# A two-layer tower on one core: 64-column causal masks, regrouped score pieces and a new task order in the expert stage, and a first-layer gate with its matrix as weights

### What does this kernel compute?

```python
# first layer, feed-forward: top-1 of 8 experts
H = gelu(xf @ W1 + b1)                                # 256 wide
probs = softmax(H @ Wg + bg)
assign = argmax(probs)
out = sum over e of where(assign == e, probs[:, e:e + 1] * (H @ Wd[e] + bd[e]), 0.0)

# second layer, feed-forward (expert stage): 4 heads, 4 experts, d = 16
sx = einsum('bsh,ndh->bnsd', x, hl_w) + hl_b
q = einsum('bnsd,neod->bneso', sx, wq)
k = einsum('bnsd,nod->bnso', sx, wk)
v = einsum('bnsd,nod->bnso', sx, wv)
causal = where(tril(ones((s, s))), 0.0, -inf)
scores = einsum('bnesd,bntd->bnest', q, k) * d ** 0.5 + causal
att = softmax(scores)
qkv = einsum('bnest,bntd->bnesd', att, v)
# then a softmax gate over the experts, a layer norm, a small MLP and a second gate
```

### What was edited?

In the expert stage each diagonal tile still gets two mask matmuls, but both now cover 64 columns; a row of the helper matrices `id2` carries the mask value to the rows that the wide product reached before. The pieces of a max task now all have one width within a bank (128, 256 or 512 columns), and one VectorE reduction reads the bank: 9 reductions per expert and head where there were 11. The number of pieces rises from 12 to 14. `mp`, which holds the partial maxima, gets a third slot per row, so the last reduction reads 96 values where it read 64. `F_ORDER`, `F_SUM_AT`, the places of the `x`, `s` and `v` tasks and the steps at which the gate's small operations run are new.

In the first layer the gate matrix (128 x 8 for each half of the hidden width) is the weight, and the hidden activations stream as 512-column products, four to a batch, into four groups of partitions of one bank. ScalarE copies that bank to SBUF, four TensorE transposes turn it, and VectorE handles both batches of a pair with one set of operations: 11 small ones per pair where there were 22.

```diff
-    k.id2 = sb("id2", [P, 2, P], BF16)
-    k.mask_q = sb("mask_q", [P, 2, P], BF16)
-    k.mask_k = sb("mask_k", [P, 2, P], BF16)
+    k.id2 = sb("id2", [P, 4, P], BF16)
+    k.mask_q = sb("mask_q", [P, 2, C], BF16)
+    k.mask_k = sb("mask_k", [P, 2, C], BF16)
...
+    def row_of_each_half(t, row, fill):
+        for half in (0, C):
+            link(pool.affine_select(out=t, in_=t, pattern=[[0, C]], compare_op=ALU.not_equal, fill=fill,
+                                    base=-half - row, channel_multiplier=1))
     link(pool.memset(k.id2[:], 0.0))
     for base in (0, -C):
-        for t in (k.id2[:, 0, 0:C], k.id2[:, 1, C:P]):
+        for t in (k.id2[:, 0, 0:C], k.id2[:, 1, C:P], k.id2[:, 2, C:P], k.id2[:, 3, 0:C]):
             link(pool.affine_select(out=t, in_=t, pattern=[[-1, C]], compare_op=ALU.not_equal, fill=1.0,
                                     base=base, channel_multiplier=1))
-    corner(k.mask_q[:, 0, 0:C], 1, BIG)
-    link(pool.memset(k.mask_q[:, 0, C:P], BIG))
-    corner(k.mask_q[:, 1, 0:C], 1, BIG)
-    corner(k.mask_k[:, 0, 0:C], -1, BIG)
-    link(pool.memset(k.mask_k[:, 1, 0:C], BIG))
-    corner(k.mask_k[:, 1, C:P], -1, BIG)
+    row_of_each_half(k.id2[:, 2, C:P], C - 1, 0.0)
+    row_of_each_half(k.id2[:, 2, 0:C], C - 1, 1.0)
+    row_of_each_half(k.id2[:, 3, 0:C], 0, 0.0)
+    row_of_each_half(k.id2[:, 3, C:P], 0, 1.0)
+    for x in range(2):
+        corner(k.mask_q[:, x], 1, BIG)
+        corner(k.mask_k[:, x], -1, BIG)
+    row_of_each_half(k.mask_q[:, 1], C - 1, BIG)
+    row_of_each_half(k.mask_k[:, 0], 0, BIG)
...
+                def gates(pair):
+                    done("gate", pair * 2 + 2)
+                    act.activation(gT[:], ps[6], ACT.Copy).then_inc(E["gT"], 1)
...
+                    if n == 1 and front is None:
+                        gates(back)
...
+                            if j == 0 and back is not None:
+                                gates(back)
...
-                        for j in range(2):
-                            done("lg", back * 2 + j + 1)
-                            act.activation(eg[:, j], lg[:, j], ACT.Exp).then_inc(E["eg"], 1)
+                        done("lg", back + 1)
+                        act.activation(eg[:], lg[:], ACT.Exp).then_inc(E["eg"], 1)
...
-                    for t in range(T):
-                        for c in range(2):
-                            last = pe.matmul(ps[6 + j][:, t * EXPERTS:(t + 1) * EXPERTS], lhsT=hT[:, j, c, t * P:(t + 1) * P],
-                                             rhs=k.wg[:, c], start=(c == 0 and t == 0), stop=(c == 1), skip_group_check=True)
+                    for c in range(2):
+                        for half in range(2):
+                            at = 32 * (2 * j + half)
+                            last = pe.matmul(ps[6][at:at + EXPERTS], lhsT=k.wg[:, c],
+                                             rhs=hT[:, j, c, half * HALF:(half + 1) * HALF],
+                                             start=(c == 0), stop=(c == 1), skip_group_check=True)
                     last.then_inc(E["gate"], 1)
+                def gates_turn(pair):
+                    done("gT", pair + 1)
+                    for t in range(4):
+                        last = pe.transpose(ps[7][:, t * P:(t + 1) * P], gT[:, t * P:(t + 1) * P], k.ident[:])
+                    last.then_inc(E["gturn"], 1)
...
-                    if n < 2:
-                        done("lg", pair * 2 + n + 1)
+                    if n == 0:
+                        done("gT", pair + 1)
+                    elif n == 1:
+                        done("lg", pair + 1)
...
+                    if n == 2 and back is not None:
+                        gates_turn(back)
...
-                def chosen(link, pair, j):
-                    b = pair * 2 + j
-                    w, l, g = wsel[:, j], lg[:, j], g1[:, j]
-                    done("gate", b + 1)
-                    link(dve.tensor_tensor(l, ps[6 + j][:, 0:T * EXPERTS].rearrange("p (t e) -> p t e", t=T),
-                                           rows(k.bg[:], T), ALU.add))
-                    link(dve.tensor_reduce(g[:, 0], l, X, ALU.max))
-                    link(dve.tensor_tensor(w, l, wide(g[:, 0], EXPERTS), ALU.is_equal))
-                    dve.tensor_tensor(l, l, wide(g[:, 0], EXPERTS), ALU.subtract).then_inc(E["lg"], 1)
-                    link(dve.tensor_tensor(w, w, rows(k.rank[:], T), ALU.mult))
-                    link(dve.tensor_reduce(g[:, 1], w, X, ALU.max))
-                    link(dve.tensor_tensor(w, w, wide(g[:, 1], EXPERTS), ALU.is_equal))
-                def weighed(link, pair, j):
-                    b = pair * 2 + j
-                    w, e, g = wsel[:, j], eg[:, j], g1[:, j]
-                    done("eg", b + 1)
-                    link(dve.tensor_reduce(g[:, 2], e, X, ALU.add))
-                    link(dve.reciprocal(g[:, 3], g[:, 2]))
-                    link(dve.tensor_tensor(e, e, wide(g[:, 3], EXPERTS), ALU.mult))
+                def chosen(link, pair):
+                    w, l = wsel[:].rearrange("p j t e -> p (j t) e"), lg[:].rearrange("p j t e -> p (j t) e")
+                    done("gturn", pair + 1)
+                    link(dve.tensor_tensor(lg[:].rearrange("p j (a t) e -> p (j a) t e", a=2),
+                                           ps[7].rearrange("p (t q x) -> p q t x", t=4, x=32)[:, :, :, 0:EXPERTS],
+                                           k.bg[:].unsqueeze(1).unsqueeze(1).to_broadcast([P, 4, 4, EXPERTS]), ALU.add))
+                    link(dve.tensor_reduce(g1[:, 0], l, X, ALU.max))
+                    link(dve.tensor_tensor(w, l, wide(g1[:, 0], EXPERTS), ALU.is_equal))
+                    dve.tensor_tensor(l, l, wide(g1[:, 0], EXPERTS), ALU.subtract).then_inc(E["lg"], 1)
+                    link(dve.tensor_tensor(w, w, rows(k.rank[:], 2 * T), ALU.mult))
+                    link(dve.tensor_reduce(g1[:, 1], w, X, ALU.max))
+                    link(dve.tensor_tensor(w, w, wide(g1[:, 1], EXPERTS), ALU.is_equal))
+                def weighed(link, pair):
+                    w, e = wsel[:].rearrange("p j t e -> p (j t) e"), eg[:].rearrange("p j t e -> p (j t) e")
+                    done("eg", pair + 1)
+                    link(dve.tensor_reduce(g1[:, 2], e, X, ALU.add))
+                    link(dve.reciprocal(g1[:, 3], g1[:, 2]))
+                    link(dve.tensor_tensor(e, e, wide(g1[:, 3], EXPERTS), ALU.mult))
...
-F_SUM_AT = (3, 6, 6, 8, 10, 11, 13, 15, 16, 17)
-F_PIECES = (
-    ((0, 0, 128, 0), (2, 0, 384, 128)),
-    ((3, 0, 512, 0),),
-    ((1, 0, 256, 0), (5, 512, 256, 256)),
-    ((4, 0, 512, 0),),
-    ((4, 512, 128, 0), (6, 512, 384, 128)),
-    ((5, 0, 512, 0),),
-    ((6, 0, 512, 0),),
-    ((7, 0, 512, 0),),
-    ((7, 512, 512, 0),),
-)
+F_SUM_AT = (3, 6, 6, 9, 10, 11, 13, 15, 16, 17)
+F_PIECES = (((0, 0, 128, 0), (2, 256, 128, 128), (4, 512, 128, 256), (6, 768, 128, 384)), ((1, 0, 256, 0), (2, 0, 256, 256)), ((6, 0, 512, 0),), ((5, 0, 512, 0),), ((3, 0, 512, 0),), ((7, 0, 512, 0),), ((4, 0, 512, 0),), ((5, 512, 256, 0), (6, 512, 256, 256)), ((7, 512, 512, 0),))
...
-F_ORDER = ('SM', '0S1', '0S1', 'MSV', 'SM', 'SM', 'SMV', 'MS', 'SMV', 'MS', 'MSV', 'MSV', 'MS', 'SMV', '01S', 'SMV', 'MSV', 'SMV')
+F_ORDER = ('MS', '0S1', '0S1', 'MSV', 'SM', 'SM', 'SMV', 'SM', '0S1', 'MVS', 'MSV', 'MSV', 'MS', '0S1V', 'MS', 'SMV', 'MSV', 'MSV')
...
-F_EXTRA = {1: (('k', 2, 0),), 2: (('q', 2, 0),), 5: (('out', -1, 0),), 8: (('q', 2, 1),), 10: (('x', 0, 0), ('s', 0, 0), ('s', 0, 1)), 13: (('v', 0, 0),)}
+F_EXTRA = {1: (('k', 2, 0),), 2: (('q', 2, 0),), 5: (('out', -1, 0),), 8: (('q', 2, 1), ('x', 0, 0), ('s', 0, 0), ('s', 0, 1)), 10: (('v', 0, 0),)}
...
-        mp = sb("f_mp", [P, 2, 32, 2], F32)
+        mp = sb("f_mp", [P, 2, 32, 3], F32)
...
-                                if part == 8:
+                                if part == 7:
                                     logits(m, n2)
-                                if part == 17:
+                                if part == 12:
                                     mixture(m, i * 2 + x // 4 - (x % 4 == 0), n2)
...
-                            if x % 2 == 0 and u == 14:
+                            if x % 2 == 0 and u == 12:
...
                         if diagonal:
                             for r in heads:
-                                pe.matmul(bank_of(j + r)[:, col + nk - P:col + nk], lhsT=k.id2[halves(r), 0],
-                                          rhs=k.mask_q[halves(r), 0], start=False, stop=False, skip_group_check=True)
+                                pe.matmul(bank_of(j + r)[:, col + nk - P:col + nk - C], lhsT=k.id2[halves(r), 0],
+                                          rhs=k.mask_q[halves(r), 0], start=False, stop=True, skip_group_check=True)
                             for r in heads:
-                                last = pe.matmul(bank_of(j + r)[:, col + nk - C:col + nk], lhsT=k.id2[halves(r), 1],
```

(58 more changed lines are left out.)

### What did one profiled run look like?

How to read it: one execution, slowest core, us unless ns; L and a number is a source line. 1 busy time by engine, 2 the same in 40 slices (tenths; PEclk the granted TensorE clock), 3 DMA queues, 4 the chain that set the end, 5 groups by cost and what they waited for, 6 DMA issues and landing times. The chain is left out here.

```text
span 5363.8 us, 122278 instructions
## 1 busy us (share of the span) xinstructions
PE 4898.8 (91%) x41817; PEld 2236.0 (42%) x41847; DVE 3805.6 (71%) x6984; ACT 3162.5 (59%) x3388; POOL 2187.5 (41%) x2110
## 2 busy tenths in 40 slices
PE   5888887999999999999999979999999999999965
PEld 3444443333333333333333334444444444444433
DVE  5566665666666666666666658888888888888878
ACT  1222221566666666666666627777777777777754
POOL 2122214333333332333333325665565556565556
PEclk8878878899999999999999969999999999999976
DMA  4111110000000000000000000000000000000001
GB/s 109 32 47 31 47 31 0 1 2 2 2 2 2 2 2 2 2 2 1 2 2 2 1 1 2 3 3 3 3 3 2 3 3 3 3 2 3 3 5 28
DMA packets 43526, 52.90 MB, mean 10 GB/s; under 512 B 33164, under 2 KB 33295, under 8 KB 42896
## 3 DMA queue, kind: packets, MB, share of 16 engines
q1 hardware_dynamic: 39160, 44.34, 3.2%
q10 hardware_dynamic: 3736, 0.38, 0.1%
HBM read 39.70 MB, written 4.19 MB: 8 GB/s over the span
## 5 line engine op out<-in xcount | busy, mean ns | idle before, releaser
L1553 DVE TENSOR_REDUCE a_mp<-psum 128x1 f32<-128x512 f32 x2072 | 1324.3, 685 | 684.5 <-PE psum L1430 677.2
L2218 DVE TENSOR_REDUCE f_mp<-psum 128x1 f32<-128x512 f32 (+2 forms) x2614 | 1344.2, 574 | 197.4 <-PE psum L2066 144.8
L2016 ACT ACTIVATE f_prob<-psum,escale_f 128x1024 f32<-128x1024 f32 x1152 | 1241.8, 1112 | 278.4 <-PE psum L2134 147.4
L1398 ACT ACTIVATE a_prob<-psum,escale 128x1024 f32<-128x1024 f32 x1024 | 1087.8, 1111 | 536.0 <-PE psum L1479 535.8
L1487 PE MATMUL psum<-a_prob,a_v 128*64 128x512 f32 x4104 | 997.5, 607 | 0.0
L2056 PE MATMUL psum<-f_kf,f_qf 64*128 64x512 f16 (+3 forms) x3138 | 674.2, 332 | 54.6 <-DVE f_mp L2218 50.0
L1904 POOL TENSOR_SCALAR f_hi<-f_raw,part 128x512 f16<-128x512 f32 x320 | 501.0, 1566 | 486.4 <-ACT f_raw L1981 486.4
L2147 PE MATMUL psum<-f_prob,f_vh 128*32 128x512 f32 (+3 forms) x6144 | 614.7, 495 | 3.1
L1318 POOL TENSOR_TENSOR a_u<-a_og,a_inv 128x512 f32<-128x512 f32 x129 | 134.6, 1043 | 1165.8 <-DVE a_inv L1568 1165.8
L2126 PE MATMUL psum<-f_qf,f_kf 64*128 64x512 f16 (+3 forms) x3074 | 512.2, 329 | 31.1 <-issue 12.0
L1487 PEld LDWEIGHTS psum<-a_prob,a_v 128*64 128x64 f32 x4104 | 249.7, 136 | 507.4 <-issue 502.1
(11 more groups left out here) (425 smaller groups left out, 7331.0 us busy)
## 6 DMA issues: line engine op xcount, KB each, us to landing
idx<-in_itok_BS_dram SPq DMA_DIRECT2D x36, 512.0 KB, 6.2
idx<-in_itok_BS_dram SPq DMA_DIRECT2D x54, 256.0 KB, 7.3
idx<-in_x_dram SPq DMA_DIRECT2D x18, 256.0 KB, 3.8
a_qh<-a_rowT SPq DMA_DIRECT2D x258, 1.0 KB
out_dram<-h SPq DMA_DIRECT2D x16, 256.0 KB, 2.6
f_qf<-f_rowT SPq DMA_DIRECT2D x130, 4.0 KB, 1.8
wd<-in_L_ffn_Wd_dram SPq DMA_DIRECT2D x2, 256.0 KB
aw<-in_L_attn_WQ_dram SPq DMA_DIRECT2D x2, 128.0 KB
```

The lines of the kernel that those rows point to most:

```text
L1398: act.activation(prob[:, part], k.psum[:, pair:pair + 2].rearrange("p b n -> p (b n)"), ACT.Exp, scale=k.escale[:]).then_inc(s.read, 1)
L1553: dve.tensor_reduce(mp[:, tg % 2, t + 4 * r, c:c + 1], bank_of(j + r), X, ALU.max)\
L2016: act.activation(prob[:, u % NPF], k.psum[:, pair:pair + 2], ACT.Exp, scale=k.escale_f[:])\
L2218: ins = dve.tensor_reduce(side[:, at:at + 1], bank_of(j + r)[:, col:col + nk], X, ALU.max)
```

### What were the times without the change?

| | before |
|---|---|
| median of 3 runs | 5362.7 us |
| lowest, highest | 5359.76, 5366.95 us |
| the profiled execution's own time | 5365.49 us |
| its span | 5363.8 us |
| mean granted TensorE clock | 0.936 |

### Did it help?

Faster: a run takes 2.7% less time than it did.

The changed kernel takes 5215.2 us (median of 4 runs, 5214.0 to 5216.1), against 5361.2 us for the kernel before in the same comparison: a ratio of 0.9729 with a 95% interval of 0.9712 to 0.9746. That is 146 us less, where 95 had been forecast, with a range down to 5215 us.

A forecast was written before the change was run, and what follows sets the result against it. The prediction took TensorE to bound the expert stage, with VectorE close behind. Masks 55, reductions 10 and first layer 30 made 95 us less, so 5268 us, between 5215 and 5325.

The forecast's parts named there:

- 55 for the masks: Expert stage: halving the width of 32 mask pairs per round takes 0.027 us off each, 55 us over 64 rounds.
- 10 for the pieces: Expert stage: evenly split reductions save VectorE 73 us in all, of which 10 us count through shorter bank waits.
- 30 for the first layer: First layer: the new gate saves 4 us per pair, 32 us for 8 pairs, of which 30 count.
- all on the engine that sets the pace: Expert stage: TensorE bounds the kernel, so all 55 us taken off its mask products count.
- 73 us in all: Expert stage: reductions of 546 + 283 ns become 687 ns, saving VectorE 1.1 us per round, 73 us in all.
- VectorE is second, so count a seventh: Expert stage: VectorE comes behind TensorE, so only 10 of its 73 us saved were counted.
- a risk of 128 more: Expert stage: the new order might add a 2 us wait per round for a bank or exponential, 128 us, giving about 5396.
- its slower example: First layer: one old gate product was taken to hold TensorE for 6.7 us.
- a gain of 3 us per batch: First layer: streaming the hidden activations through the gate takes about 3 us less per batch, before the transposes.
- 1 to 2 per pair: First layer: the added transposes cost 1 to 2 us per pair, leaving a gain of 4 us per pair.
- my 3.7: First layer: a batch's four 512-column products take 3.7 us if the two column groups run side by side, otherwise 7.4.

### Why the sum was 51 us short, and why its parts did not match

**The outcome.** The changed kernel was 146 us faster. In the two traces 76 us of that lie in setup and first layer and 70 in the expert stage. Partial kernels split the 70: masks 21, regrouped pieces 21, new order 29. The largest single cause is the new gate of the first layer, which holds TensorE for 3.64 us per pair of batches where the old one held it for 11.05: with the new gate issued three times over, 49 of the 76 us were lost again. The forecast of 95 us had the direction right, but the 5215.2 us measured lie at the very edge of the range, 5215; its three terms were 55 for the masks, 10 for the pieces and 30 for the first layer, with nothing for the order. None of the three came out near its size. They missed in both directions, 34 us too much for the masks and 86 too little for the rest, so that the time still fell inside the range is in part luck.

**Masks: forecast 55, measured 21.** Two steps were off. The smaller one is the size: with the masks alone TensorE's busy time in the stage fell by 45 us, and by 37 where VectorE's reductions had been cut to a quarter of their columns. The step that failed was "all on the engine that sets the pace". With the masks alone the stage fell by 21 us only, and TensorE's idle time in 32 rounds rose from 44.0 to 56.2 us. In the changed kernel, putting the wide masks back cost no more than 8 us of the stage. TensorE was busy for 287 of 300 us and still did not set the pace everywhere. The Trainium skill, in "Perfetto Trace Analysis" under "Identifying the Most-Contended Engine", says that the busy share of matmuls is no good measure of how close a kernel is to TensorE's peak. The trace agrees: with the same matmuls and only VectorE's reductions shortened, TensorE's busy time in the stage fell from 1832 to 1756 us.

The idle time of TensorE's matmuls, every gap of the stage added up by what ended it, says who took the rest. With the masks alone it rose from 89 to 113 us: VectorE ended 12 us more of it, ScalarE 6 us more, and for 6 us more no releaser is found (releasers are inferred from semaphores). With VectorE's reductions cut to a quarter the narrow masks again gave only 20.7 us, and the idle time rose from 61 to 77 us; there ScalarE ended 21 us more, VectorE none, and 4 us less were without a releaser. So both engines took their part of what the masks gave, and where VectorE's waits had been removed, ScalarE's stood behind them.

Where in a round that happens is seen in its units. From the starts of all exponentials in the traces I worked out the mean time from each of the 18 exponentials of a round to the next, and behind the slash the time in it in which ScalarE sat idle (in us; a unit is one of these exponentials; all rounds, but for the intervals in which an activation table was loaded; "short reduct." is the kernel before with VectorE's reductions cut to a quarter of the columns):

```
unit           3          6          9          15         2          8          12         14         16
before         1.00/0.00  1.01/0.00  1.01/0.00  1.01/0.00  2.28/0.29  2.48/0.45  1.40/0.31  2.10/0.92  1.52/0.41
masks alone    1.00/0.00  1.01/0.00  1.01/0.00  1.01/0.00  2.31/0.32  2.54/0.51  1.32/0.22  2.00/0.84  1.41/0.30
short reduct.  1.00/0.00  1.01/0.00  1.01/0.00  1.01/0.00  2.04/0.05  2.10/0.08  1.40/0.31  1.75/0.57  1.52/0.41
```

In units 3, 6, 9 and 15 ScalarE runs one exponential behind another, with no gap to lose. In units 2 and 8, and for the larger part in 14, it is VectorE: they shrink when its reductions are shortened. Units 12 and 16 don't move then, and shrink with the masks: there TensorE's stream counts. ScalarE's row shows the first sort in one glance (the timeline of before; x3 exponentials in 3.34 us and no wait in front):

```profile
4006.95 1.11 ACT L2016 ACTIVATE f_prob<-psum,escale_f 128x1024 f32<-128x1024 f32 x1
4007.98 1.02 ACT L1981 ACTIVATE f_raw<-psum 128x1024 f32<-128x1024 f32 x1
4008.90 3.34 ACT L2016 ACTIVATE f_prob<-psum,escale_f 128x1024 f32<-128x1024 f32 x3
4013.28 0.73 ACT L1986 ACTIVATE f_og<-psum 128x672 f32<-128x672 f32 x1 [1.05 <-PE psum L2097]
```

In the 5 us up to 4012 TensorE issues seven mask pairs of 128 columns, and narrowing them cannot make ScalarE pass through its queue sooner. This account of the units is read from the traces; no run with shorter exponentials tested it.

**Pieces: forecast 10, measured 21.** The saving of VectorE was overrated. I had added durations, 546 + 283 against 687 ns, to 73 us in all. But the records of two reductions that follow each other overlap by 0.08 us, whatever their width, and splitting a bank adds an overlap too. The timeline of VectorE before, with four short ones that read two banks, and after, with four that read one bank each, split evenly (a row names the form of its first instruction):

```profile
4001.51 1.42 DVE L2218 TENSOR_REDUCE f_mp<-psum 128x1 f32<-128x128 f32 x4 [0.35 <-PE psum L2066]
```

```profile
4002.32 2.49 DVE L2231 TENSOR_REDUCE f_mp<-psum 128x4 f32<-128x512 f32 x4 [0.20 <-PE psum L2085]
```

After, they start 0.60 us apart, so two banks take 1.29 us. A set of two banks saves 0.13 us, not 0.28, and VectorE's busy time fell by 16.1 us in 32 rounds (806.7 to 790.6), 32 in 64. The step that failed is "VectorE is second, so count a seventh": the stage fell by 21 us where VectorE's busy time fell by 32. Why it gave that much stays open. TensorE also issues the new pieces in another sequence, and in this step its busy time in the stage fell by 33 us at the same number of columns (1787 to 1754), while its idle time rose by 12; no run parts the two. As a rate for VectorE's time in general a seventh was not bad: cutting the reductions to a quarter took 850 us off VectorE's busy time (1614 to 764) and 105 off the stage, an eighth.

**Order: forecast 0 and a risk of 128 more, measured -29.** With the old order put back in the changed kernel the stage was 28.6 us longer, at the same work. The new order cut the waits of TensorE's weight loads for unread banks from 170.5 to 143.9 us in 32 rounds, and the idle time of its matmuls in the stage from 125 to 77 us. The mechanism that I took for the strongest way to end slower was the largest gain of the stage. The step that failed was to give it no term in the sum.

**First layer: forecast 30, measured 76.** The mechanism was right and the size off, by two terms. First, I sized one gate product by its slower example, and the new form by the lower clock, and expected a gain of 3 us per batch, of which the transposes would take 1 to 2 per pair. In fact the two products of a pair held TensorE for 11.05 us and then for 3.64, which is 7.4 us per pair, or 59 for 8 pairs; the four 512-column products of a batch, in different column groups, took 1.82 us together, and not my 3.7, because TensorE was at its upper clock. The Trainium skill says, in "TensorE: Matmul & The Clock Gate" under "Why this matters for your kernels", that small-M matmuls whose outputs lie in different groups of 32 partitions run concurrently. By that rule a batch's four products cost about two, and the trace agrees: 1.82 us, where one f32 product of this width takes 0.96 to 1.06 us at this clock. The 1 to 2 us for the transposes weren't lost, because TensorE was waiting for VectorE there.

Second, I left out the clock. In nearly every pair of before the clock fell to 1.2 GHz after about 24 of the 32 passes of the first gate product (a pass is one instruction of TensorE; each of the 16 small f32 products takes two), and a pass took 213 ns from there on where it had taken 112. At the upper level the two products would have held TensorE for 7.2 us (an estimate, 64 passes of 112 ns), so 3.9 of their 11.05 us were the clock's. The first variance product behind the gate took 1.84 us, at 1.2 GHz; after, 1.06, at 2.4 GHz, and the mean granted clock of the first layer's pairs rose from 0.81 to 0.86. With the new gate issued three times TensorE was held for 10.5 us per pair again, 6.9 us more, or 55 for 8 pairs, yet the product behind kept 1.05 us, and of the 76 us only 49 were lost. For the remaining 27 two changes are left, the faster products behind and VectorE's operations (its busy time per pair fell from 65.5 to 63.8 us); no run parts these two.

### What carries over to other kernels?

Where three engines hand banks to each other at 78 to 96% busy, time taken from one comes back only in part, and the rest turns up as waits for the others (21 of 45 us here, and 8 with other pieces and another order). The units' intervals suggest that it comes back where that engine is the last, so read each unit's interval and idle time before summing over the loop. Reordering the same work can be the largest term of a stage (29 of 70 us here); look for the longest wait in total, here TensorE's for banks that VectorE had yet to read. A product with 8 columns against full 128 x 128 weights is worth turning round: the gate held TensorE a third as long (3.64 us where it was 11.05), and the products behind it ran at the higher clock.

### What did the runs show of the hardware?

- A pass of a gate product with 8 columns against 128 x 128 f32 weights took 112 ns while the granted clock was 1.0 and 213 ns while it was 0.5. The clock fell within the first gate product of a pair, after about 24 of its 32 passes, so that product held TensorE for 4.36 us and the next for 6.69. The 512-column products behind took 1.84 us, where 1.06 is the time at the upper level.
- After streaming gate products, even 10.5 us of them in a pair, the products behind ran at the upper level. In both kernels the expert stage ran at a granted clock of 0.99 in each of five stretches of 300 us.
- Reductions of 128 and 384 columns, 283 and 546 ns each by their records, came at 1.42 us for four; two of 512 columns took 1.29 us. Reductions in a row start some 0.08 us before the record of the last one ends, whatever their width, so a sum of durations overstates what splitting costs.
- With the same matmuls TensorE's busy time in the expert stage was 1832 us in the kernel before and 1756 with VectorE's reductions cut to a quarter of their columns. Busy time holds waits.
